# The twelve products of a weight step, ordered by kind over four PSUM banks instead of bank by bank

### Which function is being tuned?

```python
q, k, v = x @ Wq.T, x @ Wk.T, x @ Wv.T            # each 2048 x 2048 weights
a = softmax(q_heads @ k_heads.T / sqrt(128))       # per token, over its 16 heads
x = layernorm(x + (a @ v_heads) @ Wo.T)
y = x @ base_w.T + base_b                          # base product of the FFN
y = y + 2.0 * lora(x)                              # 8 experts, top 2, rank 16
out = layernorm(x + y)
```

### What was edited?

In `pe_step` the one loop over the four banks, with three products inside, becomes three loops over the banks with one product each. Before: bank 0 with all three kinds, then bank 1, and so on. After: the first kind for banks 0 to 3, the second kind for banks 0 to 3, the third kind for banks 0 to 3. Waits for a free bank stay ahead of the first product into it, in the first loop; the signals that a step or a bank is done, and the low-rank product, stay behind the third kind, in the third loop.

```diff
+            last = kc == 15
             for b in range(4):
                 if kc == 0 and P:
                     if P <= 24:
...
                     else:
                         e.wait_ge(evy_ok, 4 * (P - 25) + b + 1)
                 cut = slice(b * 128, b * 128 + 128)
-                last = kc == 15
                 if j < 2:
                     e.matmul(pb[b][:, :], sh[:, cut], th, start=(kc == 0), stop=False)
+                else:
+                    e.matmul(pb[b][:, :], th[:, cut], sh, start=(kc == 0), stop=False)
+            for b in range(4):
+                cut = slice(b * 128, b * 128 + 128)
+                if j < 2:
                     e.matmul(pb[b][:, :], sh[:, cut], tl, start=False, stop=False)
+                else:
+                    e.matmul(pb[b][:, :], th[:, cut], sl, start=False, stop=False)
+            for b in range(4):
+                cut = slice(b * 128, b * 128 + 128)
+                if j < 2:
                     x = e.matmul(pb[b][:, :], sl[:, cut], th, start=False, stop=last)
                 else:
-                    e.matmul(pb[b][:, :], th[:, cut], sh, start=(kc == 0), stop=False)
-                    e.matmul(pb[b][:, :], th[:, cut], sl, start=False, stop=False)
                     x = e.matmul(pb[b][:, :], tl[:, cut], sh, start=False,
                                  stop=last and j < 4)
                 if b == 3:
```

### What did one profiled run look like?

How to read it: one execution, slowest core, us unless ns; L and a number is a source line. 1 busy time by engine, 2 the same in 40 slices (tenths; PEclk the granted TensorE clock), 3 DMA queues, 4 the chain that set the end, 5 groups by cost and what they waited for, 6 DMA issues and landing times.

```text
span 1952.1 us, 23591 instructions; the slowest of 8 cores (1944.9 to 1952.1 us)
## 1 busy us (share of the span) xinstructions
PE 1897.9 (97%) x8776; PEld 1572.6 (81%) x8776; DVE 654.2 (34%) x747; ACT 547.8 (28%) x828; POOL 228.4 (12%) x315
## 2 busy tenths in 40 slices
PE   7999999999999999999999799999999999999996
PEld 6888888888878888888888678887888788777774
DVE  3222222222333333322222344546334633353333
ACT  3222222222423333332222334334212321231110
POOL 0000000000032222100000233403100220000000
PEclk9999999999999999999999999999999999999998
DMA  7675554454475555434444556655433443436332
GB/s 197 144 188 127 124 118 119 119 118 118 120 182 144 150 148 155 119 109 130 124 124 119 155 130 179 169 145 174 141 102 115 151 140 89 116 107 195 109 117 97
DMA packets 120542, 264.96 MB, mean 136 GB/s; under 512 B 11120, under 2 KB 11376, under 8 KB 118128
## 3 DMA queue, kind: packets, MB, share of 16 engines
q1 hardware_dynamic: 101760, 197.32, 37.5%
q0 software_dynamic: 18672, 66.14, 11.7%
HBM read 221.48 MB, written 41.94 MB: 135 GB/s over the span
## 4 chain that ended last, share of the span: by engine, by line
PE 94%; POOL 1%; issue 1%; DMA 1%; DVE 1%; DVEq 0%; ACT 0%; SPq 0%; ACTq 0%; POOLq 0%
PE pb L688 17%; PE pb L689 17%; PE pb L690 17%; PE pb L684 12%; PE pb L685 12%; PE pb L686 12%; PE pb L714 2%; PE pb L773 2%; PE pb L742 1%; PE pb L698 1%; DMA v_scr<-stg 1%; POOL att L306 1%; PE pb L727 1%; PE pb L761 1%; POOL att L296 0%
## 5 line engine op out<-in xcount | busy, mean ns | idle before, releaser
L478 DVE TENSOR_TENSOR wlo<-wraw,whi 128x1024 fp32r<-128x1024 f32 x320 | 398.4, 1245 | 1162.1 <-ACT whi L379 1162.1
L379 ACT CAST whi<-wraw 128x1024 fp32r<-128x1024 f32 x320 | 336.8, 1053 | 1133.8 <-PE pb L690 725.9
L688 PE MATMUL pb<-whi,thi 128*128 128x512 f32 x1536 | 618.6, 403 | 3.2 <-DVE wlo L478 3.0
L690 PE MATMUL pb<-whi,tlo 128*128 128x512 f32 x1536 | 599.4, 390 | 0.0
L689 PE MATMUL pb<-wlo,thi 128*128 128x512 f32 x1536 | 599.4, 390 | 0.0
L684 PE MATMUL pb<-thi,whi 128*128 128x512 f32 x1024 | 403.1, 394 | 12.2 <-DMA small<-rank 12.2
L685 PE MATMUL pb<-tlo,whi 128*128 128x512 f32 x1024 | 399.7, 390 | 0.0
L686 PE MATMUL pb<-thi,wlo 128*128 128x512 f32 x1024 | 399.7, 390 | 0.0
L688 PEld LDWEIGHTS pb<-whi,thi 128*128 128x128 f32 x1536 | 289.5, 188 | 69.0 <-issue 12.3
L689 PEld LDWEIGHTS pb<-wlo,thi 128*128 128x128 f32 x1536 | 289.4, 188 | 63.8 <-issue 7.2
L690 PEld LDWEIGHTS pb<-whi,tlo 128*128 128x128 f32 x1536 | 289.0, 188 | 60.7
(11 more groups left out here) (63 smaller groups left out, 704.5 us busy)
## 6 DMA issues: line engine op xcount, KB each, us to landing
wraw<-wqT SPq DMA_DIRECT2D x64, 512.0 KB, 5.0
wraw<-wkT SPq DMA_DIRECT2D x64, 512.0 KB, 4.6
wraw<-wvT SPq DMA_DIRECT2D x64, 512.0 KB, 4.6
wraw<-woT SPq DMA_DIRECT2D x64, 512.0 KB, 4.1
wraw<-bwT SPq DMA_DIRECT2D x64, 512.0 KB, 3.8
feat<-xT SPq DMA_DIRECT2D x16, 512.0 KB, 8.2
q_scr<-stg POOLq DMA_DIRECT2D x32, 256.0 KB, 3.9
k_scr<-stg POOLq DMA_DIRECT2D x32, 256.0 KB, 3.9
```

Of the source, the lines that this page charges most:

```text
L379: e.copy(out=whi[n % 2][:].bitcast(F32R), in_=wraw[n % RAW][:]).then_inc(hi_ok, 1)
L478: e.tensor_sub(wlo[n % 2][:].bitcast(F32R), wraw[n % RAW][:], whi[n % 2][:].bitcast(F32R)).then_inc(lo_ok, 1)
L688: e.matmul(pb[b][:, :], th[:, cut], sh, start=(kc == 0), stop=False)
L690: x = e.matmul(pb[b][:, :], tl[:, cut], sh, start=False, stop=last and j < 4)
```

### How long did it take before?

| what | value |
|---|---|
| time, median of 3 runs | 1951.64 us (1951.61 to 1951.99) |
| the profiled execution's own time | 1953.67 us |
| span of its slowest core | 1952.1 us (cores 1944.9 to 1952.1) |
| TensorE matmuls busy | 1897.9 us, 97%, 8,776 of them |
| TensorE weight loads busy | 1572.6 us, 81%, 8,776 of them |
| VectorE, ScalarE, GpSimd busy | 654.2 us, 547.8 us, 228.4 us |
| granted TensorE clock, mean of that core | 0.99 of full speed |
| chain that ended last, share of TensorE | 94% |

### What did the forecast say?

The prediction took TensorE, busy for 97% of the span, to set the time. Seam waits of 29, 13 and 1 us, together 43 us and all on the path, gave 1995 us, range 1981 to 2008.

### Faster or slower?

The edit cost 2.0% of the run time.

The kernel takes 1990.70 us (executions of 1990.70 and 1990.71) against 1951.82 us before: a ratio of 1.0198, 95% interval 1.0174 to 1.0223, 38.9 us slower. The kernel is slower beyond the noise; whether by more or less than 2% the interval leaves open. Executions in which the cores of one die had a lower clock than those of the other are left out of every time here.

The account below looks back on a forecast made before the run.

Parts of the forecast that it names:

- Inside a step nothing changes: Within a weight step: no product or weight load removed, so products keep starting every 0.227 us whichever kind or bank follows.
- The prediction's own rival: At each of 7,680 products: rotating banks saves 10 ns, 77 us in all, for about 1918 us; chance of faster 0.03.
- The main cause is the wait for a bank's way out at the seams: Between output groups: all four banks finish in the last four products, so TensorE waits for copies; 43 us together.
- 24 seams behind ScalarE: Group changes waiting for a ScalarE copy: TensorE stands 1.0 to 1.3 us at each, 24 x 1.2 = 29 us.
- Eight seams behind VectorE: Group changes waiting for VectorE's addition of 0.69 us: about 1.6 us each, 13 us.
- Seven seams of the last two passes: Group changes where the extra low-rank product still spaces the banks: at most 0.2 us each, 1 us.
- All of it on the path: Whole kernel: all 43 us of seam waits lengthen the time, since the chain of waits is 94% TensorE.

### Why was the prediction right, and where its terms were off?

A seam is the change from one output group to the next: step 15 of a group, then step 0 of the next into the same four banks.

**Inside a step nothing changes: right.** The prediction said that the pitch of 0.227 us stays, whatever kind and bank come next. With the new order in the 14 middle steps alone the kernel took 1952.4 us, ratio 1.0003 to before. The prediction's own rival, 10 ns saved at each product by changing the bank more often, would by estimate have taken 14/16 of its 77 us, some 67 us, off there.

**The main cause is the wait for a bank's way out at the seams: right, and shown from two sides.** With the new order in steps 0 and 15 alone the kernel took 1992.17 us (ratio 1.0212), all of the loss. With the new order everywhere but a second set of four banks for the first twelve groups, eleven seams were free of the wait and their groups 43.52 us apart as before, not 44.72; the kernel took 1977.5 to 1978.8 us instead of 1990.70, about 13 us less, as 11 x 1.20 us. The order shortened the distance from a bank's last product to its next use from ten product starts to four, and four starts (0.91 us) don't hold four copies that take 0.59 us each and run 0.49 us apart. The page Perfetto Trace Analysis of the Trainium skill says in its section Matmuls that independent groups should rotate through different PSUM banks, so that one group's evacuation runs under the next group's matmuls; this case agrees, with 1.20 us a seam without such a rotation and none with it.

The prices of the seams below are how much TensorE falls behind the kernel before between the first product of a group's step 15 and that of the next group's step 1, read from the two timelines.

**24 seams behind ScalarE, forecast 29 us, measured 30.2 us: right, with some luck.** In the two traces 22 of these seams cost 1.20 us each and two 1.9 us. The copies agree: from the first copy of the first group to that of the 24th the trace before has 1097.50 - 55.59 = 1041.91 us, the one after 1128.76 - 58.02 = 1070.74 us, 28.8 us over 23 seams. The forecast of 1.2 us had the copies' spacing as a span (0.5 to 0.588 us; 0.49 us measured) and lacked the restart: the first weight load comes 0.11 us behind the copy, and the product behind a late one starts 0.30 us after it instead of 0.227. The two errors cancelled. The page ScalarE: Activation LUTs of the Trainium skill (section What ACT_TABLE_LOAD costs) puts the overlap of back-to-back ACTIVATEs at about 93 ns; the copies here, another instruction, overlap by about as much, 0.588 - 0.49 = 0.10 us.

At the two dearer seams products of the attention stand behind the group's step 0, and GpSimd copies their operand. The first of them, before and then after:

```profile
687.70 1.73 DVE L478 TENSOR_TENSOR wlo<-wraw,whi 128x1024 fp32r<-128x1024 f32 x1 [5.18 <-ACT whi L379]
687.72 0.62 POOL L319 COPY ytok<-att 128x512 f32<-128x512 f32 x1
```

```profile
706.18 1.31 DVE L478 TENSOR_TENSOR wlo<-wraw,whi 128x1024 fp32r<-128x1024 f32 x1 [5.96 <-ACT whi L379]
706.39 1.56 POOL L319 COPY ytok<-att 128x512 f32<-128x512 f32 x1
708.21 1.13 PE L722 MATMUL pb<-att,ytok 128*128 128x128 f32 x8 [0.64 <-POOL ytok L319]
```

GpSimd's copy now starts 0.21 us behind VectorE's subtraction, not 0.02 us, and takes 1.56 us instead of 0.62 us; TensorE waits for it. The other of the two seams shows the same (1.57 us), and so does the kernel with step 15 alone by kind (1.56 us). Why the copy is longer there no run shows.

**Eight seams behind VectorE, forecast 13 us, measured 9.6 us: mis-sized.** A bare seam did cost 1.6 us, as forecast (additions 45.15 us apart, before 43.54). Not all eight are bare: one by one they cost 0, 1.1, 1.65, 1.3, 1.6, 0.7, 1.6 and 1.6 us. Where the program puts other products between two groups, they take time in which TensorE would have stood. At the first of the eight seams 1.7 us of the attention's products stand there, and it costs nothing; at the sixth it is the router's products. The timeline after of the sixth:

```profile
1471.98 1.07 PE L698 MATMUL pb<-whi,tlo 128*128 128x512 f32 x4
...
1472.48 2.48 DVE L502 TENSOR_TENSOR ytok<-pb,xt 128x512 f32<-128x512 f32 x4 [4.28 <-PE pb L698]
...
1472.89 1.09 PE L781 MATMUL pb<-att,feat 128*128 128x136 f32 x8
...
1473.70 0.37 PEld L686 LDWEIGHTS pb<-whi,thi 128*128 128x128 f32 x2
1473.73 1.85 PE L686 MATMUL pb<-whi,thi 128*128 128x512 f32 x4
```

Two of the four banks are free by then (two loads without a gap), and the seam costs 45.62 - 44.95 = 0.67 us.

**Seven seams of the last two passes, forecast 1 us, measured 2.7 us: mis-sized.** Six cost 0.45 to 0.47 us (additions of one bank 47.53 us apart, before 47.05), not the 0.2 us at most of the prediction; one, with the router's products in it, nothing. The fourth bank's load waits there for an addition of 0.69 us that begins with the end of the very last product:

```profile
1826.99 1.27 PE L686 MATMUL pb<-whi,thi 128*128 128x512 f32 x3
...
1827.66 0.69 DVE L502 TENSOR_TENSOR ytok<-pb,xt 128x512 f32<-128x512 f32 x1 [0.40 <-PE pb L706]
...
1828.46 0.19 PEld L686 LDWEIGHTS pb<-whi,thi 128*128 128x128 f32 x1 [0.65 <-issue]
1828.49 0.47 PE L686 MATMUL pb<-whi,thi 128*128 128x512 f32 x1 [0.24 <-DVE ytok L502]
```

So the seams cost 30.2 + 9.6 + 2.7 = 42.5 us, where the prediction had 43 us: its three terms are off by +1, -3 and +2 us, and that they make up for each other is luck.

**All of it on the path: not quite.** The prediction took the loss as whole, because the chain of waits is 94% TensorE. But in other stretches, where TensorE waits for other engines, it made up 6.8 us of its lateness: 4.7 us in the group behind the 24th ScalarE seam, and 1.1, 0.5, 0.5 and 0.2 us in four others. The large one is the start of the second half's attention, whose operands wait for the last v to be stored. GpSimd's timeline before, and after:

```profile
1112.13 1.18 POOL L296 DMA_DIRECT2D att<-q_scr  x1 [10.93 <-DMA v_scr<-stg]
```

```profile
1139.07 1.19 POOL L296 DMA_DIRECT2D att<-q_scr  x1 [7.06 <-DMA v_scr<-stg]
```

The wait for the store is 3.9 us shorter, and TensorE's longest wait for GpSimd's operands 11.6 us instead of 15.8 us. In the kernel with the new order in steps 0 and 15 alone, which has the whole loss too, it was 12.7 us; in the one with step 15 alone by kind 15.8 us, in the two-set kernel 14.9 us. So the two kernels that lose about 39 us have the short wait; why the store landed sooner stays open.

The account of the two traces: 42.5 us at the seams, 6.8 us made up elsewhere, and 1.1 us more at the very start, which differs between executions (1.6 us with the new order in the middle steps alone). That is 36.8 of the 37.1 us between the two spans (38.9 us between the times, as the profiled execution before was 1.9 us above its median). The forecast of 1995 us stood 4 us above the 1990.70 us measured because it let none of the lateness be made up.

### What carries over to other kernels?

The order of independent products in a step was free here as long as it didn't change when an accumulator is finished and when it is wanted again (1952.4 us with the new order in the 14 middle steps). Before reordering, count the product starts between a bank's last product and its next first one, and compare with the spacing of the engine that empties the banks times the banks in the queue. If the order by kind is wanted, keep bank by bank in the first and the last step, or give successive groups different banks. And at each seam look for other work of the waiting engine: with the router's products in the gap a seam cost 0.67 us instead of 1.6 us. A forecast that adds up such waits should also ask which other waits of the same engine become shorter when it comes later: 6.8 us here.

### What was not expected of the hardware?

A wait ahead of a product holds its weight load as well; in this program the wait stands ahead of both, and no run put the load before it. In the stream a load starts about 0.22 us ahead of its product and under the one before (145.23 and 145.45 with two sets of banks); at a waiting seam load and product start 0.03 us apart (148.16 and 148.19 after the change), and the next product comes 0.30 us later instead of 0.227. Each stop costs some 0.08 us beyond the wait itself: with only step 15 by kind, where one bank is late, a plain ScalarE seam cost 0.41 us though that bank's product was 0.30 us late. The page TensorE: Matmul & The Clock Gate of the Trainium skill (section Step-by-step: what each phase is for) says that TensorE pulls weight loads ahead of matmuls in flight while the matmuls keep their order; the trace agrees in the stream and shows no load ahead of a wait.
